# A fused attention chain on eight cores: first weights alone, first stacks in halves, and a new order of events

## The chip, the cores and the metric

The program runs on all 8 NeuronCores of one Trainium2 chip (two dies of four cores). Each core computes two of the 16 images from start to end; the cores exchange nothing. The time is the device time of the slowest core, in microseconds (us). A comparison goes by the median of several executions.

## The reference

Four blocks follow each other on x of shape [16, 256, 32, 32], all in float32 (cut to what is computed):

```python
# 1: for each of the 128 reduced channels an attention over the 32 rows of the image
Q, K, V = (conv1x1(x, w, b).reshape(b * 128, 32, 32) for w in (Wq, Wk, Wv))
y = einsum('gij,gjn->gin', softmax(einsum('gik,gjk->gij', Q, K)), V)
x = batch_norm(conv1x1(y, Wr, br)) + x
# 2: attention over the 1024 pixels, 8 heads of 32 channels
q, k, v = split(w_qkv @ group_norm(x, 32 groups))
weight = softmax(q^T k * 32**-0.5)
x = x + w_proj @ (weight applied to v) + b_proj
# 3: linear attention
xn = group_norm(x, 16 groups); k, v = split(kv_w @ xn + kv_b)
q = softmax(k, channels) * 256**-0.5; k = softmax(k, pixels)
out = einsum('bde,bdn->ben', einsum('bdn,ben->bde', k, v), q)
x = xn + out_w @ gelu(group_norm(out)) + out_b
# 4: up by 2 (12 taps), leaky_relu(0.2) * sqrt(2), down by 2 (12 taps), rows and columns apart
```

## The kernel before, in words

A core holds an image as [128 partitions, 2 channel tiles, 1024 pixels]. The work is cut into named events, "l0ka.1" for instance: block 1's keys, first half of the pixels, of image 1. Tables (`FIRST`, `AHEAD`, `PERIOD`, `TAIL`, lines 69 to 133) give one order of all events. Every engine walks the same order (`walk`) and does its own share of each event; semaphores join the engines. So an event's place in the table sets its place on each queue: PE (TensorE), DVE (VectorE), ACT (ScalarE), POOL (GpSimd) and SP (which only issues DMAs). `BANK` says which of the eight PSUM banks an event's product fills and `BANK_FREED` what must have read that bank before.

Block 2 is the largest part. The order has three stages around it:

- **Front** (`FIRST`, `AHEAD`): block 1 of both images, its attention as 64 products of 32x32 for each half ("corr" for the scores, "av" for the values), then for image 0 the norm and the products q0, k0, q1, k1, v. A value of q and k is split into a high and a low part, `hi1` and `lo1` (two fp32r numbers), and DMAs stack three copies of 32 rows on top of each other: `qs` holds (hi, lo, hi) and `ks` (hi, hi, lo) for each head, 96 rows, so that one fp32r product gives the full sum. Six DMAs of 128 KB make a head. `stack_part` (line 481) issues them, from SP, from POOL and, for the keys of head 0, from ACT.
- **Period** (`PERIOD`): 2 images x 32 steps x 2 pairs of heads. A half-step has two logits (L1216, 128x512) with their exponentials on ACT (L1049), and every second one the products with the values (L1263). Beside them run products for the maxima of later queries (L1238) and their reductions on DVE (L796): the lead is 10 half-steps before the first logits and grows by one every second half-step. The maximum of each query is turned (`rowmax`), laid by DMA into row 96 of `qs`, and so subtracted inside the product. The first unit goes by pairs: heads 0 and 1 through all eight key tiles, then heads 2 and 3. POOL sums the exponentials. Between the half-steps stand events of the other blocks, of this image and of the other.
- **Tail** (`TAIL`): what is left of blocks 3 and 4 of both images. "hu" and "hd" are the upsampling and downsampling products of block 4 (L1490, L1500), "wd" its last product (L1510), with transposes on DVE (L926, L931) and the leaky relu on ACT (L1119).

`hi1` and `lo1` have room for one pair of q and k of four heads. The event q1a.0 (queries of heads 4 to 7) overwrites them, so its copy on ACT (`high`) waits for all stacks of heads 0 to 3. At the start SP issues the image and then all weights, image 1 among them (L500, L551), and ACT the first weights `wq0`, the vectors and the identity (L1029); the first product waits for all three of `early`.

## Time and profile before

| | us |
|---|---|
| median of 3 runs | 511.48 (511.03 to 534.75) |
| the profiled execution | 508.49 |
| its span, slowest core (core 7) | 506.7 |
| spans of the eight cores | 503.4 to 506.7 |
| PE busy, share of the span | 462.9, 91% |
| DVE, ACT, POOL busy | 327.7, 230.7, 244.6 |

The span runs from a core's first to its last instruction. Page and rows are core 7's unless they say otherwise. PE's busy time is modelled from pipelined records, so that a full column says that PE was never waiting long, not that it ran at its peak. A product of fp32 operands appears as two records.

### The profile page before, as it was taken

The numbers are of one execution on the slowest core, as the hardware profiler recorded it, in microseconds if no ns is written. First come the engines' busy times: TensorE is split into PE (matmuls) and PEld (weight loads), VectorE is DVE, ScalarE is ACT, GpSimd is POOL, SyncE is SP. The second block draws the span as 40 slices with busy tenths as digits, with TensorE's granted clock in tenths as the row PEclk, the third lists the DMA queues.
The fourth block names the chain that finished last, engine by engine and source line by source line (L and its number), as shares of the span: only waits on it lengthen the run. The fifth ranks groups of instructions, "written<-read, shape, count | busy, mean of one in ns | idle before, by whom it ended". The sixth has DMA issues, their size and how long they took to land.

```text
span 506.7 us, 7796 instructions; the slowest of 8 cores (503.4 to 506.7 us)
## 1 busy us (share of the span) xinstructions
PE 462.9 (91%) x3093; PEld 235.3 (46%) x3093; DVE 327.7 (65%) x571; ACT 230.7 (46%) x407; POOL 244.6 (48%) x121
## 2 busy tenths in 40 slices
PE   0989896999999999999999999999999899996794
PEld 0464652744434545544445564444565345662330
DVE  0266844977787996677776967994202698664484
ACT  1311221154446565566554555656885414563141
POOL 6000030067839959949779569599698000000000
PEclk9977897899999999999999999999999999999798
DMA  8500046500500004600360000000000000011002
GB/s 212 179 4 1 3 100 153 124 2 0 124 3 1 2 0 107 144 2 1 89 161 1 1 1 1 3 0 3 0 1 1 1 0 1 0 43 41 0 1 83
DMA packets 10068, 20.20 MB, mean 40 GB/s; under 512 B 2288, under 2 KB 3312, under 8 KB 10032
## 3 DMA queue, kind: packets, MB, share of 16 engines
q1 hardware_dynamic: 9024, 17.65, 13.4%
q0 software_dynamic: 432, 1.18, 1.0%
q10 hardware_dynamic: 576, 0.87, 0.7%
q8 instruction: 24, 0.39, 0.3%
q14 instruction: 12, 0.10, 0.1%
HBM read 4.95 MB, written 2.10 MB: 14 GB/s over the span
## 4 chain that ended last, share of the span: by engine, by line
PE 68%; DVE 14%; issue 10%; DMA 3%; ACT 2%; SPq 2%; POOL 0%; ACTq 0%; POOLq 0%
PE ps L1187 22%; PE ps L1216 13%; PE ps L1263 13%; PE ps L1238 10%; DVE mxh L796 5%; DMA ident<-in_ident 2%; DVE st L674 1%; PE ps L1490 1%; PE ps L1447 1%; PE ps L1273 1%; PE ps L1276 1%; SPq L487 1%; PE ps L1479 1%; PE ps L1363 1%; PE ps L1375 1%
## 5 line engine op out<-in xcount | busy, mean ns | idle before, releaser
L593 POOL TENSOR_TENSOR acc<-acc,prob 128x1024 f32<-128x1024 f32 x81 | 189.8, 2376 | 9.1 <-ACT prob L1049 7.7
L1049 ACT ACTIVATE prob<-ps 128x512 f32<-128x512 f32 x256 | 140.2, 595 | 88.0 <-PE ps L1216 83.0
L796 DVE TENSOR_REDUCE mxh<-ps 128x1 f32<-128x512 f32 x256 | 159.8, 680 | 30.3 <-PE ps L1238 29.7
L1216 PE MATMUL ps<-qs,ks 97*128 97x512 f32 x256 | 117.1, 468 | 1.0 <-ACT prob L1049 0.5
L1238 PE MATMUL ps<-ks,qs 96*128 96x512 f32 x256 | 102.7, 414 | 3.2 <-DVE mxh L796 1.5
L1216 PEld LDWEIGHTS ps<-qs,ks 97*128 97x128 f32 x256 | 47.7, 188 | 69.4 <-ACT prob L1049 52.3
L1263 PE MATMUL ps<-prob,vo 128*32 128x512 f32 x512 | 74.9, 604 | 1.3 <-ACT prob L1049 1.3
L586 POOL TENSOR_TENSOR acc<-prob 128x1024 f32<-128x1024 f32 x16 | 37.7, 2371 | 75.3 <-ACT prob L1049 67.9
L602 POOL TENSOR_TENSOR rstd<-gve,minus_half 128x2 f32<-128x2 f32 x6 | 4.2, 697 | 124.0 <-DVE gve L704 124.0
L1238 PEld LDWEIGHTS ps<-ks,qs 96*128 96x128 f32 x256 | 48.6, 190 | 24.7 <-DVE mxh L796 15.4
L1187 PE MATMUL ps<-stream,wq 128*128 128x512 f32 x48 | 26.3, 705 | 11.4 <-DMA ident<-in_ident 11.4
L1187 PE MATMUL ps<-xn,wqk 128*128 128x512 f32 x64 | 34.8, 683 | 0.5 <-DVE k L748 0.3
L1119 ACT ACTIVATE u<-ps 128x1024 f32<-128x1024 f32 x16 | 15.6, 1023 | 34.8 <-PE ps L1490 31.3
L1187 PE MATMUL ps<-wkv,xn 128*128 128x256 f32 x128 | 29.8, 382 | 0.4 <-ACT xn L1099 0.4
L1078 ACT ACTIVATE hi<-ps,vec 128x512 fp32r<-128x512 f32 x16 | 11.0, 688 | 37.8 <-PE ps L1187 23.5
L1187 PEld LDWEIGHTS ps<-wkv,xn 128*128 128x128 f32 x128 | 23.9, 190 | 6.6 <-issue 2.9
L1263 PEld LDWEIGHTS ps<-prob,vo 128*32 128x32 f32 x512 | 11.8, 108 | 28.5 <-issue 24.8
L785 DVE SCALAR_TENSOR_TENSOR lo<-ps,vec,hi 128x512 fp32r<-128x512 f32 x16 | 11.9, 741 | 16.7 <-ACT hi L1078 16.7
L1187 PEld LDWEIGHTS ps<-stream,wq 128*128 128x128 f32 x48 | 10.4, 224 | 24.0 <-issue 12.4
L1187 PEld LDWEIGHTS ps<-xn,wqk 128*128 128x128 f32 x64 | 13.6, 220 | 14.4 <-issue 12.0
L1187 PE MATMUL ps<-qe,wo 128*128 128x512 f32 x32 | 15.7, 649 | 5.0 <-ACT qe L1168 5.0
L1490 PE MATMUL ps<-qe,up_m 64*128 64x512 f32 x64 | 16.1, 614 | 0.6 <-DVE qe L918 0.6
(150 smaller groups left out, 482.3 us busy)
## 6 DMA issues: line engine op xcount, KB each, us to landing
qs<-hi SPq DMA_DIRECT2D x28, 128.0 KB, 2.4
ks<-hi SPq DMA_DIRECT2D x28, 128.0 KB, 2.3
stream<-in_x SPq DMA_DIRECT2D x4, 512.0 KB, 10.1
out<-xn SPq DMA_DIRECT2D x4, 512.0 KB, 2.6
qs<-lo SPq DMA_DIRECT2D x14, 128.0 KB, 2.4
ks<-lo SPq DMA_DIRECT2D x14, 128.0 KB, 2.3
wqk<-in_wqk SPq DMA_DIRECT2D x1, 512.0 KB, 7.4
wkv<-in_wkv SPq DMA_DIRECT2D x1, 512.0 KB, 9.9
```

What stands on the lines that cost most here:

```text
L586: pool.tensor_tensor(acc[:, total, :], prob[:, before // 2 % PROBS, was, :], prob[:, now, heads, :], ALU.add).then_inc(add_ok.sem, 1)
L593: pool.tensor_tensor(acc[:, total, :], acc[:, total, :], prob[:, now, heads, :], ALU.add)\
L785: dve.scalar_tensor_tensor(out=lo1[:, part, at], in0=ps[:, bank, :], scalar=v("b_qk", k), in1=hi1[:, part, at].bitcast(F32), op0=ALU.add, ...
L796: dve.tensor_reduce(mxh[:, k, e:e + 1], ps[:, max_bank(b, at), :], AX_X, ALU.max, negate=True).then_inc(max_ok.sem, 1)
L1049: act.activation(prob[:, at % PROBS, h, :], ps[:, k % 2, :], ACT.Exp).then_inc(p_ok.sem, 1)
L1078: act.activation(hi1[:, part, hf * HALF:(hf + 1) * HALF], ps[:, bank, :], ACT.Identity, bias=v("b_qk", k)).then_inc(hi1_ok.sem, 1)
L1119: act.activation(u2[i][:, q // 2, q % 2, :, :].rearrange("p a n -> p (a n)"), both(bank), ACT.Prelu, alpha=SLOPE).then_inc(u2_ok.sem, 1)
L1187: ins = pe.matmul(dst, lhsT, rhs, start=(n == 0), stop=(n == len(pairs) - 1))
L1216: pe.matmul(ps[:, k % 2, :], ks[0:STACK + 1, (u // 2) * Q4 + head, s * P:(s + 1) * P], qs[0:STACK + 1, u, head, :], start=True, stop=True) ...
L1238: pe.matmul(ps[:, max_bank(b, k), :], qs[0:STACK, u, head, tile * P:(tile + 1) * P], ks[0:STACK, (u // 2) * Q4 + head, e * HALF:(e + 1) * ...
L1263: ins = pe.matmul(ps[DH * head:DH * head + DH, 4, :], vo[:, tile, (u // 2) * Q4 + head, :], prob[:, (b * STEPS + n) % PROBS, h, :], start= ...
L1490: ins = pe.matmul(ps[:, bank + a, :], up_m[at, :], u1[i][at, half, p * HALF:(p + 1) * HALF], start=True, stop=True)
```

## The change

1. **First weights alone.** `wq0` has a semaphore of its own, `wq_in`. PE's first product waits for it and for the image's first half, no longer for the vectors and the identity; those are waited for at the first product that reads the identity.
2. **Loads for the image.** SP issues the two halves of image 0, waits until they have landed, and only then image 1 and the other weights.
3. **Small products in runs of 16.** The events "corr" and "av" are cut in four (`QUARTERS`): "corr0.0", "corr0x.0", "corr0y.0", "corr0z.0" have 16 products each and can stand apart in the order.
4. **Second half of the first queries last.** Image 0's events come as q0a, k0a, k0b, q0b. The queries of heads 0 to 3 are stacked in two halves of 64 KB (`first_queries`). The first half goes right after q0a for heads 0 and 1; the keys, with the first half of heads 2 and 3, after k0b; the second half after q0b, onto semaphores `late_stack`, which PE awaits at unit 1 and ACT at q1a.0.
5. **Norms.** The last step of the norm that ran half on DVE, half on ACT runs on ACT alone for image 1 in block 2 and image 0 in block 3.
6. **New order.** All tables are new (`FIRST`, `AHEAD`, `PERIOD`, `TAIL`, `BANK`, `BANK_FREED`); a line or two of each stands below.

```diff
 FIRST = (
-    "flipq.0", "flipk.0", "l0qa.0", "l0qb.0", "flipv.0", "soft0a.0", "soft0b.0", "soft2a.0", "l0ka.0", "l0kb.0",
+    "l0qa.0", "flipq.0", "l0qb.0", "l0ka.0", "l0kb.0", "flipk.0", "l0va.0", "l0vb.0", "soft1.0", "corr0.0",
 ...
 AHEAD = {
-    1: ("q1b.0",), 4: ("k1a.0",), 7: ("joinf.0", "v0a.0", "v0b.0"), 8: ("rowmaxf.0",), 9: ("v1a.0",),
+    0: ("av1z.1",), 1: ("y0b.1",), 2: ("q1a.0", "q1b.0"), 5: ("k1a.0", "v0a.0"), 7: ("joinf.0", "v0b.0"),
+    8: ("rowmaxf.0", "y0t.1", "k1b.0"), 9: ("v1a.0", "wr0a.1"),
 ...
+        def first_queries(engine, half, h, signals):
+            for r, of in enumerate((hi1, lo1, hi1)):
+                engine.dma_start(qs[DH * r:DH * r + DH, half, h, :].bitcast(F32),
+                                 of[DH * h:DH * h + DH, 0, half * HALF:(half + 1) * HALF].bitcast(F32))\
+                    .then_inc(signals.sem, 16)
 ...
+                if event == "q0a.0":
+                    sp.wait_ge(hi1_ok.sem, hi1_ok(0, 1))
+                    sp.wait_ge(lo1_ok.sem, lo1_ok(0, 1))
+                    first_queries(sp, 0, 0, stack_ok[0])
+                elif name in ("q0b", "q1b", "k0b", "k1b"):
                     if event == "q0b.0":
-                        stack(0, 0, 0, (0,))
+                        sp.wait_ge(hi1_ok.sem, hi1_ok(0, 4))
+                        sp.wait_ge(lo1_ok.sem, lo1_ok(0, 4))
+                        for h in (0, 2):
+                            first_queries(sp, 1, h, late_stack[h])
                     elif event == "k0b.0":
-                        stack(0, 0, 1, (1,))
-                        for part in range(2):
-                            stack_part(sp, 0, part, 2, stack_ok[2])
+                        sp.wait_ge(hi1_ok.sem, hi1_ok(0, 3))
+                        sp.wait_ge(lo1_ok.sem, lo1_ok(0, 3))
+                        stack_part(sp, 0, 1, 1, stack_ok[1])
+                        first_queries(sp, 0, 2, stack_ok[2])
+                        stack_part(sp, 0, 1, 2, stack_ok[2])
 ...
             load(0)
-            for n, (dst, src) in enumerate(loads):
+            sp.wait_ge(x_in[0][1].sem, x_in[0][1](0, 1))
+            load(1)
+            for dst, src in loads:
                 sp.dma_start(dst[tuple(slice(None) for _ in dst.shape)], src).then_inc(consts_in.sem, 16)
-                if n == 4:
-                    load(1)
 ...
+            def stack_third():
+                pool.wait_ge(stack_ok[0].sem, stacked(0, 0))
+                pool.wait_ge(hi1_ok.sem, hi1_ok(0, 3))
+                pool.wait_ge(lo1_ok.sem, lo1_ok(0, 3))
+                first_queries(pool, 0, 3, pool_stack[3])
+                stack_part(pool, 0, 1, 3, pool_stack[3])
+            def stack_late():
                 pool.wait_ge(hi1_ok.sem, hi1_ok(0, 4))
                 pool.wait_ge(lo1_ok.sem, lo1_ok(0, 4))
-                stack_part(pool, 0, 1, 3, pool_stack[3])
+                for h in (1, 3):
+                    first_queries(pool, 1, h, late_stack[h])
 ...
+                        for h in range(Q4):
+                            act.wait_ge(late_stack[h].sem, 3 * 16)
 ...
-                act.activation(dst[:, 1, :], src[:, 1, :], ACT.Identity, scale=ga[:, n, 1:2], bias=gb[:, n, 1:2])\
-                    .then_inc(ok.sem, 1)
+                for ct in range(0 if n + i == 1 else 1, CT):
+                    act.activation(dst[:, ct, :], src[:, ct, :], ACT.Identity, scale=ga[:, n, ct:ct + 1],
+                                   bias=gb[:, n, ct:ct + 1]).then_inc(ok.sem, 1)
 ...
-            pe.wait_ge(early_in.sem, 16 * len(early))
+            pe.wait_ge(wq_in.sem, 16)
```

How the tables move instructions is shown at three places. The first is PE between block 1's first products and the products of the small attention of image 0 (L1363 and L1375 before, L1430 and L1445 in the change, are the 32x32 products; `ident` x `ident` is the one-column product that opens a bank). Before:

```order
L1187 MATMUL ps<-stream,wq 128x512 [waits x_in10]
L1187 MATMUL ps<-stream,wq 128x512
L1353 MATMUL ps<-ident 128x1 [waits tr0,l0_sb]
L1363 MATMUL ps<-kT_0,qT_0 32x32 x64
L1353 MATMUL ps<-ident 128x1 [waits l0_sb]
L1363 MATMUL ps<-kT_0,qT_0 32x32 x64
L1187 MATMUL ps<-stream,wq 128x512 [waits x_in11,l0_sb]
L1187 MATMUL ps<-stream,wq 128x512
L1353 MATMUL ps<-ident 128x1 [waits pT0_ok,tr0,l0_sb]
L1375 MATMUL ps<-vT_0,xn 32x32 x64
L1353 MATMUL ps<-ident 128x1 [waits l0_sb]
L1375 MATMUL ps<-vT_0,xn 32x32 x64
```

and now:

```order
L1417 MATMUL ps<-ident 128x1 [waits early_in,tr0,l0_sb]
L1430 MATMUL ps<-kT_0,qT_0 32x32 x64
L1417 MATMUL ps<-ident 128x1 [waits early_in]
L1430 MATMUL ps<-kT_0,qT_0 32x32 x64
L1247 MATMUL ps<-stream,wq 128x512 [waits x_in10,l0_sb]
L1247 MATMUL ps<-stream,wq 128x512
L1247 MATMUL ps<-stream,wq 128x512 [waits x_in11,l0_sb]
L1247 MATMUL ps<-stream,wq 128x512
L1417 MATMUL ps<-ident 128x1 [waits pT0_ok,tr0,l0_sb]
L1445 MATMUL ps<-vT_0,xn 32x32 x64
L1247 MATMUL ps<-stream,wq 128x512 [waits l0_sb]
L1247 MATMUL ps<-stream,wq 128x512
```

Image 1's first queries (`x_in10`, event l0qa.1) no longer stand ahead of the scores but behind them, and two products of image 1 (l0ka.1) stand between the first half of the values and the second, which follows this piece. The quarters stand side by side here: 64 products in a row, as before.

The second place is PE at the first maxima (L1300) of image 0:

```order
L1445 MATMUL ps<-t_0,k_0 32x32 x48
L1300 MATMUL ps<-ks,qs 128x512 [waits stack_ok0]
L1300 MATMUL ps<-ks,qs 128x512
L1445 MATMUL ps<-t_0,k_0 32x32 x16
L1300 MATMUL ps<-ks,qs 128x512 [waits pool_stack1,stack_ok1]
L1300 MATMUL ps<-ks,qs 128x512 x3
L1247 MATMUL ps<-xn,wqk 128x512 [waits y0_ok]
```

where before stood

```order
L1375 MATMUL ps<-t_0,k_0 32x32 x64
L1187 MATMUL ps<-xn,wqk 128x512 [waits y0_ok]
L1187 MATMUL ps<-xn,wqk 128x512
L1238 MATMUL ps<-ks,qs 128x512 [waits stack_ok0]
L1238 MATMUL ps<-ks,qs 128x512
L1238 MATMUL ps<-ks,qs 128x512 [waits pool_stack1,stack_ok1]
```

Six products for maxima now come ahead of q1a.0 (`xn,wqk`); before, q1a.0 came ahead of all of them. This is the one place where a run of small products is cut. On DVE six reductions stand ahead of q1a.0's low part, where none stood.

The third place is PE in the tail, at the third norm of image 1 (`mv,avg`). Before, nothing stood between it and the products that wait for the gelu (`g2_ok`):

```order
L1187 MATMUL ps<-k_1,ctx 128x512
L1187 MATMUL ps<-k_1,ctx 128x512 [waits qc_ok]
L1187 MATMUL ps<-k_1,ctx 128x512
L1200 MATMUL ps<-mv,avg 128x4 [waits gn_v2,qc_ok]
L1187 MATMUL ps<-qe,wo 128x512 [waits g2_ok,qc_ok]
L1187 MATMUL ps<-qe,wo 128x512
```

and now hu13.0, hd11.0 and wd1.0 of image 0 do:

```order
L1561 MATMUL ps<-qe,up_m 128x512 [waits qc_ok]
L1561 MATMUL ps<-qe,up_m 128x512
L1260 MATMUL ps<-mv,avg 128x4 [waits gn_v2]
L1571 MATMUL ps<-u_0,dn_m 32x512 [waits u2_ok,o2_ok]
L1571 MATMUL ps<-u_0,dn_m 32x512 x7
L1581 MATMUL ps<-k_0,dn_m 32x512 [waits d1_ok,ctx_ok,o2_ok]
L1581 MATMUL ps<-k_0,dn_m 32x512 x7
L1247 MATMUL ps<-qe,wo 128x512 [waits g2_ok]
```

These three moved from ahead of the context and query products of image 1 to behind them.

## Rows read from the trace of the kernel before

**Rows 1.** Busy time by stage: PE, PEld, DVE, ACT, POOL, then granted clock, DMA share, GB/s

```profile
11.42:61.40 49.98, 45.33 (x846) 27.55 (x846) 29.50 (x59) 10.44 (x14) 1.62 (x3) 0.84 0.19 56
61.40:102.05 40.65, 34.66 (x358) 20.62 (x358) 24.77 (x37) 7.43 (x11) 4.88 (x9) 0.82 0.49 118
102.05:391.80 289.75, 287.31 (x1385) 140.83 (x1385) 199.58 (x356) 167.20 (x315) 228.71 (x99) 1.00 0.12 28
391.80:463.50 71.70, 68.55 (x348) 36.99 (x344) 49.19 (x84) 31.90 (x55) 1.39 (x2) 1.00 0.02 8
```

**Rows 2.** DMAs of the first us: size, us from issue to landing

```profile
wq<-in_wq ACTq DMA_DIRECT2D x1, 384.0 KB, 6.9
stream<-in_x SPq DMA_DIRECT2D x1, 512.0 KB, 8.7
```

**Rows 3.** PE's timeline in the front: start, duration, operation, count, idle before

```profile
11.42 13.69 PE L1187 MATMUL ps<-stream,wq 128*128 128x512 f32 x28 [11.42 <-DMA ident<-in_ident]
25.16 2.03 PE L1363 MATMUL ps<-kT,qT 32*32 32x32 f32 x128
40.80 5.78 PE L1187 MATMUL ps<-stream,wq 128*128 128x512 f32 x8
46.41 3.60 PE L1187 MATMUL ps<-qT,wr 128*128 128x512 f32 x8
53.28 0.95 PE L1436 MATMUL ps<-vec,wp 128*128 128x1 f32 x8
61.41 9.26 PE L1187 MATMUL ps<-xn,wqk 128*128 128x512 f32 x16 [0.32 <-DVE k L748]
```

**Rows 4.** A stretch at the lower clock, columns as in rows 1

```profile
41.00:45.00 4.00, 4.00 (x5) 1.65 (x6) 3.86 (x14) 0.38 (x1) 0.00 (x0) 0.50 0.00 0
```

**Rows 5.** Timelines of DVE, SP, POOL and ACT at the first stacks

```profile
68.72 0.74 SPq L489 DMA_DIRECT2D qs<-hi  x1
71.43 0.75 DVE L785 SCALAR_TENSOR_TENSOR lo<-ps,vec,hi 128x512 fp32r<-128x512 f32 x1 [0.72 <-ACT hi L1078]
73.76 0.49 POOL L487 DMA_DIRECT2D ks<-lo  x1
74.04 2.10 ACTq L487 DMA_DIRECT2D ks<-lo  x1
85.52 1.52 ACT L1078 ACTIVATE hi<-ps,vec 128x512 fp32r<-128x512 f32 x2 [14.12 <-DMA ks<-lo]
```

**Rows 6.** DMA issues of 68 to 86 us, the last keys of POOL and ACT

```profile
ks<-lo POOLq DMA_DIRECT2D x1, 128.0 KB, 8.4
ks<-lo ACTq DMA_DIRECT2D x1, 128.0 KB, 9.3
```

**Rows 7.** Timelines of PE and DVE from the stacks to the first logits

```profile
78.96 0.42 PE L1375 MATMUL ps<-t,k 32*32 32x32 f32 x11 [3.77 <-issue]
86.91 2.47 DVE L796 TENSOR_REDUCE mxh<-ps 128x1 f32<-128x512 f32 x4
98.41 0.17 DVE L810 TENSOR_REDUCE stat<-mxh 128x8 fp32r<-128x16 f32 x1
102.05 0.50 PE L1216 MATMUL ps<-qs,ks 97*128 97x512 f32 x1 [0.40 <-DMA qs<-srow]
```

**Rows 8.** Chain of waits at a norm in the period: start, duration, instruction

```profile
184.31 1.25 ACT xn L1099
```

**Rows 9.** PE's timeline: a late reduction in the period

```profile
331.95 0.50 PE L1238 MATMUL ps<-ks,qs 96*128 96x512 f32 x1 [0.67 <-DVE mxh L796]
```

**Rows 10.** PE's timeline in the tail

```profile
436.11 1.99 PE L1490 MATMUL ps<-qe,up_m 64*128 64x512 f32 x8
454.94 1.09 PE L1510 MATMUL ps<-k,dn_m 64*32 64x512 f32 x16
466.48 0.36 PE L1200 MATMUL ps<-mv,avg 128*128 128x4 f32 x2 [3.00 <-DVE mv L691]
471.84 8.72 PE L1187 MATMUL ps<-qe,wo 128*128 128x512 f32 x16 [5.00 <-ACT qe L1168]
```

169 lines of the change are left out of this document (92 added, 77 removed), and 110 rows, old and new, of tables (BANK, FIRST, PERIOD, TAIL).

## The prediction

> **What bounds the kernel now.** I read the spans and clocks of the cores first (no core stands apart: 503.4 to 506.7 us), then the busy time by stage, then each engine's timeline at the edges of the stages. The stages are in [rows 1]. In the period, 102.05 to 391.80, PE is busy 287.31 of 289.75 us at granted clock 1.00: PE's own work sets it, and only work taken out of it, or a new wait put into it, changes its length. The start of the tail is nearly the same, 68.55 of 71.70 us. What can be won lies at the edges. In the front PE waits 11.42 us for the first loads [rows 3], has a mean clock of 0.84 and 0.82 [rows 1], and ends on the stacks: the copy of q1a.0 waits 14.12 us for the last DMA of heads 0 to 3 [rows 5], and only behind it DVE takes the maxima that the first logits at 102.05 need [rows 7]. In the tail PE waits 3.00 us at the third norm of image 1 and 5.00 us for the gelu [rows 10].
>
> **The sum** is made against the profiled execution (508.49 us, span 506.7); the median shown, 511.48, is 3.0 us longer, and I move it by the same difference. I follow the critical chain of the front in absolute times of the trace.
>
> *First product.* It waited for the last of three loads on ACT's queue. Now it needs the weights, landed at 0.73 + 6.9 = 7.6 us, and the image's first half, landed at 0.73 + 8.7 = 9.4 with the other weights' loads beside it [rows 2]. With those held back I take 8.8. Bounds: 9.4 (no help from the quieter queues) and 7.6. Gain 2.6 us (2.0 to 3.8). The wait that SP takes in exchange delays image 1 and the weights by some 8 us: image 1 is first read some 27 us in, the other weights at wr0a.0, so I cost it at nothing; without that cover a load that took 10 us would stop PE.
>
> *Scores.* Before, they began 13.7 us after the first product [rows 3], with 28 records ahead of them. Four records (l0qa.1) leave, 1.7 us, but ACT's copy of the last values, 0.7 us and its signal, is no longer hidden behind them: 12.9 us, so 21.7.
>
> *To block 1's output (wr0a.0).* Before 46.41. The scores take 5.6 us as before, to 27.3: the quarters stand side by side, so cutting them costs and gives nothing there. Then PE has four pairs of products of image 1 (6.9 us at the high clock) and two runs for the values (4.2). Clock: at 41 to 45 it stood at 0.50 [rows 4], the lower level of 1.2 GHz, after the small products, and the eight records at 40.80 took 5.78 us where the eight at 46.41 took 3.60 [rows 3]. Twice as many large products as before now fall between the small ones. I add 5.2 us (bounds: 0, if the clock holds; 6.9, if all four pairs run at half speed), which gives 43.8 us, gain 2.6.
>
> *To q0a.0.* Before 15.0 us later (61.41). The bias products, 0.95 us, have left this stretch, and DVE's chain of norm and softmax stays: 14.4, so 58.2, gain 3.2. The slow start of q0a to q0b (9.26 us for 16 records [rows 3]) I leave as it is.
>
> *Stacks.* Before, SP's first stack was issued at 68.72 and ACT could go on at 85.52 [rows 5]: 16.8 us for 24 DMAs of 128 KB, 3.1 MB, some 190 GB/s, all three queues running full. Now 0.4 MB (first halves of heads 0 and 1) goes 4.7 us after q0a.0 begins, at 63; the keys follow once three of the four halves have a low part, at 67.4 (before at 72.2, [rows 5]); 2.75 MB remain, 14.5 us at that rate, to 82. Two things stretch it: ACT's three issues took until 76.14 [rows 5], 3.9 us, and q0b's copy now stands behind them on ACT's queue, so its low part and the late halves start at 71 to 72.5; and POOL waits for head 0's six DMAs before it issues its twelve. I take 84.5 for the low part of q1a.0, before 86.24. Bounds 79.5 and 92.5.
> For head 0's keys, ACT's last one landed 9.3 us after its issue [rows 6] while SP and POOL had a backlog. With POOL held back I take 73 to 75.
> By the Trainium skill ("DMA: Bandwidth & Descriptors", Queues, rings and completion order), each DMA engine takes turns between the queue rows that have work, packet by packet. By that, head 0's 0.4 MB beside one other queue would be through in 0.8 MB at 190 GB/s, 4 us and landing, at about 72; the rows alone give up to 78. The sum does not hang on it, as the next step shows.
>
> *Maxima and first logits.* Before: 16 reductions at 0.6 us and two low parts lay between q1a.0's low part and the join, 12.2 us. Now six reductions and y0b (4.3 us) fit ahead of it if head 0 is there by 80; ten are left, with two low parts and the product k1a.0 between: 9 us, join at 93.5, gain 4.9. A stall for instructions like the 3.77 us at 78.96 [rows 7] would be covered here. Behind the join PE has more to do than before: k1b.0 (1.7), v1a.0 and wr0a.1 (0.9), and y0t.1 (2.0) on DVE ahead of that. The maxima's row would be ready 3.6 us after the join as before [rows 7]; PE's queue takes 5.3. First logits at 98.8, **gain 3.2 us**.
>
> *Period.* k1b.0 and wr0a.1 have left it (2.6 us), the bias has entered (0.95): −1.6. The maxima over k2 move behind the last reduction, which removes the 0.67 us of [rows 9]. Against it, both norms now take ACT two passes of 1.25 us [rows 8] where DVE did one beside it: the exponentials queue behind them, and PE, whose next event needs the result, waits about 0.8 us more each time (bounds 0 and 2.5). Sum **−0.7 us**. The new waits `late_stack` at unit 1 stand 10 half-steps behind the landing: nothing.
>
> *Tail.* hu13.0 (half of 1.99), hd11.0 and wd1.0 (1.0 each [rows 10]) leave PE's full queue ahead of the third norm of image 1 and go into its 8 us of waiting: −3.1, of which hu11.0 gives nothing back, since kk0.1 waits for the second norm anyway and loses about 1 us of cover; a wait of 0.8 us for DVE goes too: −2.5 by my count. wd1.0 waits for DVE's transposes, which stand behind the norm's factors, and ends 0.4 us after the gelu. The slow clock behind the gap (8.72 us for 16 records [rows 10], 6.9 at full) I leave. At the end hu13.1 stands ahead of wd0.1, which shortens the wait for its copy by 0.5. Sum **−2.6 us** (−0.5 to −4.5).
>
> Together −6.5 us: span 500.2, profiled execution 502.0, median **505.0 us**.
>
> **The rivals.** Two per cent, 10.2 us, is about what a measurement of this kernel tells from no change.
>
> *The front keeps everything (chance 0.23).* First product at 7.6, no slow clock between the small products, so q0a.0 at 53.7 and the stacks through by 78.5. For: on core 7 the stretch at 41 to 45 cost 2.3 us only, and PE has fewer gaps there now. Against: 0.50 has followed every phase of small products. First logits at 94.3, gain 7.8; with 0.7 and 3.5 in the tail −12, **499.5 us**.
>
> *POOL's queue ends last (chance 0.12), slower than before.* POOL's second batch waits for all six stacks of head 0. POOL's nine DMAs before were freed by the same low part as SP's first at 68.72, and the last landed at 73.76 + 8.4 = 82.2 [rows 5, 6]: 13 us. If head 0 lands only 11 us after 67.4 (ACT's did, at 83.3 after 72.2), the twelve DMAs, 1.0 MB, end at 91.4, q1a.0's low part is at 92.5, join 101.5, first logits 107: +5.0, against −0.7 and −2.6, +1.7, **513.2 us**. It decides from a landing of head 0 after about 73.5. Against: SP would have POOL's bandwidth meanwhile.
>
> *The new waits eat it (chance 0.15).* Both norms cost PE their full 2.5 us (+3.4 over my count) and the tail gives 0.5 only, since the chain stats, norm, gelu is not shorter: −3.2 + 2.7 − 0.5, −1.0, **510.5 us**.
>
> *The change does not do what it says.* The runs of 16 stand apart in one place only, so that part may do nothing; it carries no term of mine.
>
> **How the numbers follow.** The forecast has 0.50; its own range is 501 to 509. The range that leaves out no more than 2 in 10 takes in part of the first rival and the second: 498 to 513. Faster by over 2% (under 501.3) holds most of the first rival and a little of the forecast's lower edge, 0.27; slower by over 2% (over 521.7) needs a wait that I have not seen, 0.03; within 2% 0.70.
>
> **What would show it.** In the changed kernel's profile: PE's first product at 8.5 to 9.1; block 1's output products at 43 to 45 with clock 0.50 ahead of them; the copy of q1a.0 released by a DMA at 82 to 84; first logits at 97 to 100; in the period PE over 99% busy apart from one wait below 1 us at each of the two norms on ACT; in the tail three products between 464 and 472 less the shift, and a wait for the gelu below 2 us. The forecast is wrong if PE's queue, and not the stacks, is late at q1a.0, or if the period's 289.75 us move by more than 2.

## The result, and the profile after

| | before | changed |
|---|---|---|
| median, us | 511.25 (509.52 to 534.75, 4 runs) | 497.88 (497.09 to 513.85, 4 runs) |
| the profiled execution | 508.49 | 497.93 |
| its span, slowest core | 506.7 (core 7) | 496.1 (core 6) |
| PE busy, share of the span | 462.9, 91% | 461.6, 93% |

The ratio is 0.974 (95% interval 0.971 to 0.977): faster, by 13.4 us between the medians and 10.6 us between the profiled executions. I had said 505.0 with a range from 498 to 513 and gave "within 2%" a chance of 0.70. The time lies 7.1 us below the forecast and just outside the range, and the gain is over 2%.

On some chips and in some executions a core or a die ran at a lower clock; the comparisons and the stage lengths below leave those executions and cores out.

The stages of the changed kernel, core 6, columns as in [rows 1]: first product to q0a.0, to the first logits, to the last logits, to the products behind the gelu of image 1, to the end.

```profile
8.24:56.79 48.55, 43.54 (x838) 25.76 (x839) 29.84 (x58) 10.55 (x14) 1.62 (x3) 0.95 0.27 78
56.79:97.68 40.89, 37.43 (x363) 23.52 (x364) 24.77 (x38) 7.90 (x12) 7.57 (x15) 0.81 0.49 117
97.68:385.96 288.28, 286.25 (x1393) 142.19 (x1391) 200.26 (x358) 169.57 (x317) 228.97 (x99) 1.00 0.12 28
385.96:461.81 75.85, 68.53 (x347) 36.23 (x343) 51.40 (x98) 35.52 (x58) 2.08 (x3) 0.97 0.02 8
461.81:496.10 34.29, 25.82 (x167) 9.40 (x160) 22.17 (x21) 7.76 (x8) 0.00 (x0) 0.90 0.11 46
```

The kernel before, cut at the same events (core 7; the period of [rows 1] was cut 1.4 us ahead of the last logits, here it runs up to them):

```profile
102.05:393.20 291.15, 288.71 (x1388) 141.51 (x1389) 199.58 (x356) 167.48 (x315) 228.71 (x99) 1.00 0.12 28
393.20:471.84 78.64, 67.51 (x345) 36.64 (x343) 52.74 (x100) 35.96 (x58) 2.08 (x3) 0.98 0.04 14
471.84:506.70 34.86, 26.70 (x160) 9.02 (x160) 21.09 (x20) 7.87 (x8) 0.00 (x0) 0.89 0.08 31
```

So of the 10.6 us between the spans 4.4 are won before the first logits (102.05 to 97.68), 2.9 in the period, 2.8 from the last logits to the gelu's products, and 0.6 behind them. The granted clock from the first product to q0a.0 is 0.95, where it was 0.84 [rows 1].

The front in the changed kernel, PE's timeline of core 6, to be held against [rows 3]:

```profile
8.24 13.42 PE L1247 MATMUL ps<-stream,wq 128*128 128x512 f32 x24 [8.24 <-DMA stream<-in_x]
22.75 2.09 PE L1430 MATMUL ps<-kT,qT 32*32 32x32 f32 x128
28.21 5.12 PE L1247 MATMUL ps<-stream,wq 128*128 128x512 f32 x8
35.31 1.98 PE L1247 MATMUL ps<-stream,wq 128*128 128x512 f32 x4
39.27 1.98 PE L1247 MATMUL ps<-stream,wq 128*128 128x512 f32 x4
42.44 3.67 PE L1247 MATMUL ps<-qT,wr 128*128 128x512 f32 x8 [1.19 <-DVE qT L826]
56.79 9.72 PE L1247 MATMUL ps<-xn,wqk 128*128 128x512 f32 x16 [0.56 <-ACT xn L1159]
```

Only the eight records behind the scores are slow (5.12 us). The pairs at 35.31 and 39.27, between and behind the two halves of the values, take 1.98 us for four, the speed of a granted clock of 1.00, the upper level of 2.4 GHz. Where the eight at 40.80 in [rows 3] were still slow, PE now waits 1.19 us for DVE.

The stacks and the join, ACT, POOL and DVE of core 6:

```profile
66.22 1.47 ACTq L516 DMA_DIRECT2D ks<-hi  x2
72.27 0.50 POOL L524 DMA_DIRECT2D qs<-hi  x1 [7.82 <-DMA ks<-lo]
82.78 1.27 ACT L1137 ACTIVATE hi<-ps,vec 128x512 fp32r<-128x512 f32 x2 [13.43 <-DMA qs<-hi]
83.50 1.41 DVE L842 SCALAR_TENSOR_TENSOR lo<-ps,vec,hi 128x512 fp32r<-128x512 f32 x2 [5.60 <-ACT hi L1137]
92.51 0.17 DVE L867 TENSOR_REDUCE stat<-mxh 128x8 fp32r<-128x16 f32 x1
```

ACT issues the first keys of head 0 at 66.22, and POOL, which waits for them, goes on at 72.27: head 0 has landed by 72. The copy of q1a.0 is still released by the last stack, at 82.78 instead of 85.52 [rows 5], and the join comes at 92.51 instead of 98.41 [rows 7].

The third norm and the gelu of image 1, PE's and ACT's rows, to be held against [rows 10]:

```profile
454.98 0.39 PE L1260 MATMUL ps<-mv,avg 128*128 128x4 f32 x2 [1.85 <-DVE mv L748]
455.30 1.09 PE L1571 MATMUL ps<-u,dn_m 64*32 64x512 f32 x16
459.92 1.96 PE L1581 MATMUL ps<-k,dn_m 64*32 64x512 f32 x16 [3.53 <-DVE k L983]
461.81 8.51 PE L1247 MATMUL ps<-qe,wo 128*128 128x512 f32 x16
457.86 2.37 ACT L1228 ACTIVATE qe<-qe,gb,ga 128x1024 f32<-128x1024 f32 x2 [2.35 <-DVE gb L780]
```

The wait of 3.00 + 5.00 us has become 1.85 + 3.53, and the gelu (over at 460.23) is no longer what PE waits for: wd1.0 behind DVE's transposes is.

### The profile page after: what moved, and what is told of

It is laid out like the page before. It is cut to its first block, busy times and chain, and to the rows that moved or that the text cites. A ratio compares the mean times of both kernels' runs of the same rounds, so it can differ in the third digit from the quotient of the medians.

```text
span 496.1 us, 7823 instructions; the slowest of 8 cores (491.9 to 496.1 us)
## 1 busy us (share of the span) xinstructions
PE 461.6 (93%) x3093; PEld 237.1 (48%) x3093; DVE 328.4 (66%) x569; ACT 232.8 (47%) x409; POOL 247.5 (50%) x127
## 3 DMA queue, kind: packets, MB, share of 16 engines
q1 hardware_dynamic: 9120, 17.65, 13.9%
## 4 chain that ended last, share of the span: by engine, by line
PE 73%; DVE 10%; issue 10%; SPq 2%; DMA 2%; ACT 2%; POOLq 0%; POOL 0%; ACTq 0%; DVEq 0%
PE ps L1247 24%; PE ps L1276 15%; PE ps L1325 14%; PE ps L1300 11%; DVE mxh L853 2%; SPq L524 2%; PE ps L1561 2%; DMA stream<-in_x 1%; PE ps L1518 1%; PE ps L1335 1%; PE ps L1338 1%; DVE k L983 1%; ACT xn L1159 1%; DVE st L731 1%; DVE qe L975 1%
## 5 line engine op out<-in xcount | busy, mean ns | idle before, releaser
L1300 PE MATMUL ps<-ks,qs 96*128 96x512 f32 x256 | 102.7, 417 | 0.9
L1300 PEld LDWEIGHTS ps<-ks,qs 96*128 96x128 f32 x256 | 48.9, 193 | 19.6 <-DVE mxh L853 10.2
L1247 PEld LDWEIGHTS ps<-wv,xn 128*128 128x128 f32 x128 | 16.6, 206 | 2.2 <-DVE lo L842 0.8
```

Source lines behind the costliest of these rows:

```text
L1247: ins = pe.matmul(dst, lhsT, rhs, start=(n == 0), stop=(n == len(pairs) - 1))
L1300: pe.matmul(ps[:, max_bank(b, k), :], qs[0:STACK, u, head, tile * P:(tile + 1) * P], ks[0:STACK, (u // 2) * Q4 + head, e * HALF:(e + 1) * ...
```

## The experiments

Stage lengths below are means over the cores of the profiled execution, cut at the same events as above: "head" is first product to q0a.0, "stacks" q0a.0 to the first logits, then the period, "tail" to the gelu's products, and "end" to PE's last product.

| kernel | first product | head | stacks | period | tail | end |
|---|---|---|---|---|---|---|
| before | 10.82 | 50.15 | 39.55 | 291.19 | 78.66 | 30.50 |
| changed | 8.25 | 48.32 | 39.09 | 288.31 | 75.87 | 29.63 |
| changed, again | 8.59 | 47.67 | 38.53 | 288.29 | 75.85 | 29.79 |
| changed, third | 8.51 | 47.94 | 38.79 | 288.28 | 75.86 | 29.75 |

The changed kernel repeats the means of its period and tail to 0.03 us, so that what an edit does there can be read off one profile; the head scatters by half a microsecond and the stacks by as much. "By the mean spans" means: each kernel's mean span over cores and executions is set against that of the kernel before in its own session. Where a run moves events, the PSUM banks of events around them and what frees these banks (`BANK`, `BANK_FREED`) were laid out anew as well; the diffs below leave that out.

**The same kernel again** (no edit).

> The changed kernel once more, for the size of the gain. The profiled executions differ by 10.6 us (508.49 and 497.93), the medians by 13.4. If the 3.0 us by which I lifted the median over the profiled execution is scatter from one execution to the next, the changed kernel stays at 497.1 to 498.0 and the kernel before spreads over 508.5 to 511.5, so that the gain is 11 to 13 us. If each kernel has a fixed distance between a profiled execution and a plain one, that distance is 3 us for the kernel before and 0 here in every pair.

495.8 to 497.7 us against 510.3 to 513.4 for the kernel before in the same session: ratio 0.971 (0.968 to 0.973), 14.8 us between the means. Over 14 executions of the kernel before, the mean span of the cores is 506.9 us and the slowest core stands 3.1 above it; the changed kernel has 493.5 and 1.7. The lowest mean clock of any core is 0.939 before and 0.964 now. The profiled execution of the kernel before, with a mean of 505.3 and its slowest core 1.4 above, was a lucky one. Scatter, then, and the changed kernel has less of it. Nor does profiling seem to shorten an execution: in the run of the kernel before with parts 1 and 2 (below) the profiled one has a mean span of 503.7, all ten together 503.8.

**The start undone** (parts 1 and 2).

```diff
             pe.wait_ge(wq_in.sem, 16)
+            pe.wait_ge(early_in.sem, 16 * len(early))
...
-            sp.wait_ge(x_in[0][1].sem, x_in[0][1](0, 1))
-            load(1)
-            for dst, src in loads:
+            for n, (dst, src) in enumerate(loads):
                 sp.dma_start(...)
+                if n == 4:
+                    load(1)
```

> The changed kernel with its parts 1 and 2 undone: PE's first product waits for the vectors and the identity too, and the loads are issued in the order of the kernel before, without SP's wait. Theory (the front is one chain, and what the first product gains arrives at the first logits whole): first product at 10 to 11.6 us on the cores, 2.6 later than now, first logits 2.6 later (mean over the cores 98.2 instead of 95.7), time +2.6. Rival (the stacks or PE's queue at q1a.0 set the end of the front): first logits less than 1 us later. Second rival (the loads also speed or slow what comes later): more than 4 us.

First product 11.18 on the mean of the cores, head 47.94, stacks 38.76, the rest unchanged to 0.03; 500.2 us in the mean against 497.0, +3.2 (+2.6 by the mean spans). What is lost at the first product, 2.6 to 2.9, arrives at the end whole.

**Only SP's wait undone** (the second hunk above without the first).

> The changed kernel with part 2 alone undone: the weights still alone on their semaphore, but SP issues the image's halves and then all other loads without its wait. If holding back the other loads is what lands the image early, the first product stands at 9.4 (the landing of the image beside the other loads in the kernel before), 1.1 later than now, and the time is 1.1 longer. If the semaphore alone does it, the first product stays at 8.2 and the time is the same within 0.3. First logits follow the first product in either case by my theory.

First product 9.13, 0.5 to 0.9 later than in the changed kernel; time 497.5, +0.4. Neither case as I had put it: holding the other loads back is worth half a microsecond, and the semaphore for the weights alone the other two.

**The kernel before with parts 1 and 2 alone.**

> The kernel before with parts 1 and 2 alone, its order as it was. First product at 8.3 on the mean of the cores instead of 10.8. Theory (one chain): first logits and end 2.5 us earlier. Rival (the order of the kernel before ties up the front: its PE reads image 1 earlier, at 22 to 25 us, and that image now lands later by the wait of SP): PE waits for image 1 ahead of the scores, and the gain is under 1.5 us.

First product 8.55, head 50.0, stacks 39.54, time 508.7 in the mean against 511.8: −3.1 us, ratio 0.994 (0.991 to 0.996). The new start is worth 3 us on either side, and PE does not wait for image 1. This profile also shows the scatter: on cores 2 and 6 the tail takes 80.3 us, on the other six 78.6. PE's clock on core 2, and then on core 0, behind the last logits:

```profile
395.00:400.00 5.00, 5.00 (x19) 1.67 (x12) 2.40 (x7) 2.85 (x3) 0.46 (x1) 0.75 0.01 3
395.00:400.00 5.00, 5.00 (x13) 2.16 (x12) 3.27 (x6) 2.48 (x3) 0.00 (x0) 1.00 0.00 0
```

On core 2 (core 6 does the same) the clock fell there (0.75 in the mean of the window, 0.50 in part of it) after PE's wait of 1.28 us for an exponential; core 0 had the same wait and kept 1.00.

**The norms half on DVE again** (part 5 undone).

```diff
-                for ct in range(0 if n + i == 1 else 1, CT):
+                for ct in range(1, CT):
...
-                    if i == 0:
-                        apply_norm(0, xn1, stream[i], xn1_ok)
+                    apply_norm(0, xn1, stream[i], xn1_ok)
```

> The changed kernel with part 5 alone undone: the last step of both norms again half on DVE, half on ACT. My prediction's term (PE waits 0.8 us longer at each of the two norms, 1.6 in all, for ACT's two passes) would make the period, first to last logits, 286.7 us instead of 288.29 and the time 1.6 us shorter. Theory now: PE's idle time ahead of the norm's users was 0.16 us in both kernels, so both passes are covered by the other events in the order; period 288.3 within 0.3 and time the same within 0.5.

Period 287.62 on the mean, −0.67; time 497.4 (its mean span is 13.9 us below that of the kernel before in the session, the changed kernel's was 13.5 below in its own). Between my old term (1.6) and the new theory (nothing): ACT's second passes cost 0.67 us together; PE's idle time in the period falls by 0.47 without them.

**k1b.0 and wr0a.1 back in the period.**

```diff
-    8: ("rowmaxf.0", "y0t.1", "k1b.0"), 9: ("v1a.0", "wr0a.1"),
+    8: ("rowmaxf.0", "y0t.1"), 9: ("v1a.0",),
...
-        3: ("join0.0",), 5: ("rowmax0.0",), 9: ("wr0b.1",),
+        3: ("wr0a.1", "join0.0"), 5: ("rowmax0.0",), 9: ("k1b.0", "wr0b.1"),
```

> The changed kernel with k1b.0 and wr0a.1 back in the period (after half-steps 9 and 3). They are 1.7 and 0.9 us of PE. If the period is PE's own work, it grows by 2.6 to 290.9 us. If PE's queue behind the join sets the first logits (5.17 us on the slowest core in the changed kernel, 3.6 us before), the first logits come 1.5 us earlier; together +1.1 us. Rival (the place is free in front of the first logits since PE waits there for the row anyway): first logits the same, time +2.6. Second rival (new waits in the period for k1b.0's low part on DVE): more than +3.

Period 290.52, +2.2; stacks 37.57, −1.1 to −1.5; time +1.9 by the mean spans (11.6 and 13.5 us below the kernel before), while the stages of the profile add up to +0.7 to +1.1. PE's timeline on core 6 at the first logits:

```profile
97.27 0.50 PE L1470 MATMUL ps<-qs,ks 97*128 97x512 f32 x1 [0.34 <-DMA qs<-srow]
```

Here PE waits for the row again, as in [rows 7]; in the changed kernel PE's own queue reached the first logits 5.17 us behind the join, with no wait. The two events cost about a microsecond there and save 2.2.

**hu13.0, hd11.0 and wd1.0 back ahead of the third norm.**

```diff
-    ..., "hu12.0", "ctx0a.1", "ctx1a.1", "qn1.1", ..., "qT1a.1", ...
-    "stats3b.1", "hu13.0", "norm3a.1", "norm3b.1", "hd11.0", "wd1.0", "z0a.1", ...
+    ..., "hu12.0", "hu13.0", "ctx0a.1", "ctx1a.1", "hd11.0", "qn1.1", ..., "qT1a.1", "wd1.0", ...
+    "stats3b.1", "norm3a.1", "norm3b.1", "z0a.1", ...
```

> The changed kernel with hu13.0, hd11.0 and wd1.0 back ahead of the third norm of image 1. From the last logits to the products behind the gelu 75.85 us now, 78.66 before. My prediction's term makes it 75.85 + 2.5 = 78.4. Second question, the clock: the executions of the kernel before have cores with a mean granted clock down to 0.939 (14 executions, mean span 506.9, slowest 3.1 us above the mean), those of the changed kernel none below 0.964 (slowest 1.7 above). If PE's long wait for the gelu (8 us in two pieces) makes that scatter, it comes back here: clocks under 0.955 on some cores and an end behind the gelu over 30.5 us instead of 29.7, time +4. If it comes from other stages, the clocks stay above 0.96 and the time is +2.5.

Tail 77.55, +1.7; end 30.84, +1.1; time +3.4 by the mean spans (10.0 and 13.5 us below the kernel before), 2.8 of it in these two stages. The long wait is back on PE of core 7:

```profile
456.82 0.35 PE L1407 MATMUL ps<-mv,avg 128*128 128x4 f32 x2 [3.00 <-DVE mv L895]
462.17 10.04 PE L1394 MATMUL ps<-qe,wo 128*128 128x512 f32 x16 [5.00 <-ACT qe L1375]
```

Whether the scatter comes back is not shown. The lowest clocks of single cores are 0.950 to 0.956, but the kernel of the next run, in the same session and with the tail as changed, has 0.952 to 0.955 too; and the slowest core stands 2.1 above the mean, between the 1.7 and 2.3 of the three other kernels of the session. In the profile itself four cores have an end of 31.2 to 32.2 us, where the three others have one such core or none.

**The two halves of the values side by side.**

```diff
-    "av0x.0", "y0t.0", "av0y.0", "av0z.0", "flipk.1", "l0ka.1", "av1.0", "av1x.0", "av1y.0", "av1z.0", "l0kb.1",
+    "av0x.0", "y0t.0", "av0y.0", "av0z.0", "flipk.1", "av1.0", "av1x.0", "av1y.0", "av1z.0", "l0ka.1", "l0kb.1",
```

> The changed kernel with the two products of l0ka.1 moved from between the first and second half of image 0's values to behind them, so that 256 small products stand in a row as in the kernel before. Theory (the products between them hold the clock): the granted clock falls to 0.50 behind the values, the 8 products behind take 5.5 to 6 us instead of 3.96, block 1's output products start at 44 instead of 42.2 on the mean, first logits and time +1.5. Rival (the clock's fall comes from the scores, and the order of the values does nothing): clock 1.00 there, output products at 41.5 to 42.3, time the same or 0.5 us shorter, since the turn on DVE is covered by more products.

PE's timeline on core 6, the run of values and what follows:

```profile
38.06 1.32 PE L1445 MATMUL ps<-vT,xn 32*32 32x32 f32 x78 [0.66 <-issue]
39.30 5.40 PE L1247 MATMUL ps<-stream,wq 128*128 128x512 f32 x8
```

The eight records take 5.40 us instead of 3.96, the granted clock from 40 to 42 us is 0.50, the lower level of 1.2 GHz, and the stall for instructions of [rows 7] is back in small. Head 50.67, +1.7 to +1.9 beside the other kernels of the session (48.8 to 49.0), stacks 39.62, up to +0.9; time 499.8, +2.2 by the mean spans (11.2 and 13.5 us below the kernel before). The clock is at 0.50 in this place on all eight cores, and on none in the three other kernels of the session. The theory holds, and up to block 1's output products so does its price: they start at 44.2 on the mean, 1.4 later behind the first product than in the other kernels of the session, for 1.5 foreseen. The rest of the 2.2 us arises behind them: 0.4 us more up to q0a.0, where all eight cores stand at 0.81 for about four of the microseconds from 50 to 56 and the other kernels at 1.00, and up to 0.9 in the stacks, for which no cause is shown.

**Whole stacks** (part 4 undone; the events come as q0a, q0b, k0a, k0b and are stacked as in the kernel before).

```diff
-                    first_queries(sp, 0, 0, stack_ok[0])
...
-                        stack_part(sp, 0, 1, 1, stack_ok[1])
-                        first_queries(sp, 0, 2, stack_ok[2])
-                        stack_part(sp, 0, 1, 2, stack_ok[2])
+                        stack(0, 0, 1, (1,))
+                        for part in range(2):
+                            stack_part(sp, 0, part, 2, stack_ok[2])
```

> The changed kernel with part 4 undone: q0a, q0b, k0a, k0b in this order, whole stacks of 128 KB, issued as in the kernel before, the order of all else as changed. From q0a.0 to the first logits it is 39.1 us on the mean of the cores in the changed kernel, 39.5 before. Theory A (the last stack sets q1a.0's copy, and the bytes are the same): the copy waits to within 1 us of the same time, but the six maxima of heads 0 and 1 cannot be taken ahead of it, since head 0 lands at 78 to 80 instead of 72, so that the join is 1 to 3 us later and the time +1 to +3. Theory B (PE's and DVE's queues behind q1a.0 have slack): the time is the same within 0.7.

Stacks 42.16, +3.1 to +3.6; head, period and tail as in the changed kernel. Half of the cores have an end of 32.4 to 32.7 us on this chip, with a granted clock of 0.81 in it, the others 29.3 to 29.9. The time, 503.1 in the mean, has no fair partner on this chip and is not used. PE and ACT of core 1:

```profile
75.83 1.22 PE L1422 MATMUL ps<-ks,qs 96*128 96x512 f32 x2 [7.43 <-DMA ks<-lo]
82.36 0.69 ACT L1261 ACTIVATE hi<-ps,vec 128x512 fp32r<-128x512 f32 x1 [17.20 <-PE ps L1371]
```

PE stands for 7.43 us before its first maximum, with q1a.0 in the queue behind it; the copy of q1a.0 is then released by PE, not by a stack. The new order, with six maxima ahead of q1a.0, is 2.6 us worse than the old one (42.16 against 39.55) as long as head 0 lands late, and 0.5 to 1.0 better once part 4 lets it land at 72.

**Without POOL's wait for head 0.**

```diff
             def stack_third():
-                pool.wait_ge(stack_ok[0].sem, stacked(0, 0))
```

> The changed kernel without POOL's wait for head 0's stacks ahead of its second batch; POOL then issues at 66.5 instead of 72.3 us. Theory (bandwidth decides, 3.1 MB in all): head 0 lands at 75 to 78 instead of 72, the last stack lands at the same time or up to 1 us earlier, first logits within 0.7 of the changed kernel's. Rival (POOL's queue ended last, as my prediction's second case had it): the copy of q1a.0 comes 3 us earlier and the time falls by 2 or more.

Stacks 38.53 on four cores, the same as before the edit. On three of them the landing of head 0's keys is in the trace: 7.7 to 8.8 us behind ACT's first issue of them, where the changed kernel has 4.9 to 6.5, and at 73.2 to 74.6 us, earlier than the theory had it. On seven of the eight cores the copy of q1a.0 is now released by PE, so the stacks are through a little earlier, but the first logits do not come earlier. Nothing here speaks for the rival of my prediction in which POOL's queue ends last.

**wd1.0 behind the gelu's products.**

```diff
-    ..., "norm3b.1", "hd11.0", "wd1.0", "z0a.1", ..., "wu00.1", "wu01.1", "hu00.1", "zt1.1", ...
+    ..., "norm3b.1", "hd11.0", "z0a.1", ..., "wu00.1", "wu01.1", "zt1.1", "wd1.0", "hu00.1", ...
```

> The changed kernel with wd1.0 moved from ahead of the products that wait for the gelu to behind wu01.1 of image 1. Now PE waits 3.53 us for wd1.0's transposes on DVE and starts the products behind the gelu at 461.81 on the slowest core, while the gelu ends at 460.23. Theory (wd1.0, not the gelu, is the last wait): from last logits to those products 74.4 us instead of 75.85; 1.0 us of wd1.0 goes partly into a wait of 0.59 us behind wu01.1, so the time is 0.9 to 1.1 us shorter. Rival (the clock is at 0.50 behind a longer gap, and wd1.0 in its new place delays the transposes of image 1 on DVE): the end is 1 us or more longer, and the time is the same or longer.

Tail 74.32, −1.53 as the theory has it. The end is compared with the kernel of the run with whole stacks, whose tail is the changed one and which ran on the same chip: 31.6 to 32.5 us here on cores 4 to 7, 29.3 to 29.9 there on cores 0 to 3, 2.6 us more on the mean (on cores 0 and 1 here and 4 to 7 there the granted clock was 0.81 in a part of it). First line: this kernel, core 5. Second: the one with whole stacks, the same core.

```profile
457.39 9.97 PE L1394 MATMUL ps<-qe,wo 128*128 128x512 f32 x16 [3.43 <-ACT qe L1375]
461.17 8.59 PE L1371 MATMUL ps<-qe,wo 128*128 128x512 f32 x16
```

The same 16 records take 1.4 us more, and 1.1 more on the mean of the cores (9.5 against 8.4); another 1.0 is wd1.0 itself, which found no wait to hide in. Where wd1.0 is in the wait the clock stands at 0.50 until about 464, 2.8 us behind the start of these records; here until about 463, 5.7 us behind it. That fits a recovery that starts with wd1.0's products and, without them, only with the gelu's. The rival was right, and the theory counted only the wait: 1.5 us are won and 2.1 to 2.6 lost. The executions themselves, 510.2 to 512.5 us, are no measure of it on this chip.

**The kernel before, profiled again** (no edit).

> The kernel before, profiled a second time. In the 14 undisturbed plain executions its mean span over the cores is 506.9 us, in the profiled one 505.3, and the slowest core is 3.1 us above the mean instead of 1.4. If the profiled execution on which my sum rests was a lucky one, this profile has cores on which a stage is longer than on others by the granted clock: from the last logits to the products behind the gelu 80.3 us on some instead of 78.6 (as on 2 of 8 cores of the kernel before with the new loads), and an end behind the gelu of up to 32.6. If the profiler itself shortens the execution, the stages are 78.6 and 30.5 on all cores again.

Inconclusive. This chip ran the kernel before at 519 to 528 us, half of its cores with a period of 303 to 306. On cores 2 to 5, with the usual period, the tail is 78.6 to 78.8 on all and the end 30.5, 31.5, 34.8 and 33.5: the end scatters too, but none of these four shows the 80.3 (core 1, whose period is 303.5, does).

**The kernel before with the three products of the tail moved as the change does.**

```diff
-    ..., "hu12.0", "kmax0.1", "hu13.0", "vv2.1", ..., "kexp1.1", "hd11.0", "ctx0a.1", ..., "qT1a.1", "wd1.0", ...
-    ..., "o21b.1", "norm3a.1", "norm3b.1", "z0a.1", ...
+    ..., "hu12.0", "kmax0.1", "vv2.1", ..., "kexp1.1", "ctx0a.1", ..., "qT1a.1", ...
+    ..., "o21b.1", "hu13.0", "norm3a.1", "norm3b.1", "hd11.0", "wd1.0", "z0a.1", ...
```

> The kernel before with hu13.0, hd11.0 and wd1.0 alone moved into the waits at the third norm and the gelu of image 1, as the change does. Theory (these three are the tail's gain and half the scatter): last logits to the products behind the gelu 76.9 us instead of 78.66, end behind the gelu 29.7 instead of 30.5, time 3 us shorter than the kernel before (2.9 were lost when they were put back in the changed kernel), lowest clock of a core 0.945 and more. Rival (the other moves of the tail's order matter as much): less than 1.5 us shorter.

Tail 78.94 to 78.96 on three of four cores, +0.3 instead of −1.8, and 80.56 on core 5; end 30.2 to 30.4, −0.3. The times of this chip, 524.1 to 526.8 against 519.0 to 526.1 for the kernel before, show no gain either. The theory fell. First line: the kernel before, core 7. The others: this kernel, core 1.

```profile
440.84 0.41 PE L1421 MATMUL ps<-ident,cmx 128*128 128x128 f32 x2 [0.82 <-DVE cmx L870]
438.17 0.41 PE L1569 MATMUL ps<-ident,cmx 128*128 128x128 f32 x2 [1.65 <-DVE cmx L1017]
443.25 7.19 PE L1595 MATMUL ps<-v,k 128*128 128x257 f32 x32 [0.62 <-ACT k L1305]
462.69 0.36 PE L1347 MATMUL ps<-mv,avg 128*128 128x4 f32 x2 [1.94 <-DVE mv L838]
```

In the old order the three products were cover for waits further up, for the maxima over the keys above all. Taken away, they leave 1.65 us of waiting there instead of 0.82, and 0.62 where none was. In the changed kernel the product of the key maxima, at 429.35, has no wait ahead of it: wd0.0 and hu11.0 now stand there as cover, so the three are not missed.

**hu12.0 moved as well, norms half on DVE.**

```diff
-    ..., "kexp1.1", "hu12.0", "ctx0a.1", ..., "stats3b.1", "hu13.0", "norm3a.1", ...
+    ..., "kexp1.1", "ctx0a.1", ..., "stats3b.1", "hu12.0", "hu13.0", "norm3a.1", ...
```

> A candidate: the changed kernel with hu12.0 too moved behind the query products, next to hu13.0, into the 1.85 us wait ahead of the third norm, and the norms half on DVE again. hu12.0 takes 1.0 us out of PE's full queue, the norms gave 0.4 to 0.7. Theory: from last logits to the products behind the gelu 74.9 us instead of 75.85, period 287.6, time 1.5 us shorter than the changed kernel. Rival (ACT's second leaky relu there delays the gelu by 1 us, or PE's shorter queue only lengthens the wait): 0 to 0.6 us shorter.

Tail 75.77, −0.08, which is what the rival had: the wait at the norm falls from 1.85 to 0.99 us, and a new one stands where hu12.0 was.

```profile
447.08 3.72 PE L1666 MATMUL ps<-v,k 128*128 128x257 f32 x16 [0.95 <-ACT v L1297]
```

So the changed kernel's tail has no full queue left to take work from. Its first stages ran long on this chip, which granted 0.81 at most for the first 150 us and more, and are not compared.

**Large products between the two runs of image 1's scores.**

```diff
-    "wr0a.0", ..., "l0va.1", "l0vb.1", "flipv.1", "norm1a.0", "corr0.1", ..., "norm1b.0", "corr1.1", ..., "q0a.0",
+    "wr0a.0", ..., "l0va.1", "norm1a.0", "corr0.1", ..., "norm1b.0", "l0vb.1", "flipv.1", "corr1.1", ...,
+    "soft0a.1", "q0a.0", "k0a.0", "k0b.0", "soft0b.1", "soft1.1", "q0b.0", "soft2a.1", ...
```

> A candidate and a test of the clock: the changed kernel with the large products of l0vb.1 between the first and the second run of 128 small products of image 1's scores (before, both products of image 1's values stood ahead of the norm), and the softmax of image 1 behind the first low parts on DVE. In the changed kernel the clock is at 0.50 behind the two runs and the 16 records of q0a to k0b and q0b take 9.72 us instead of 6.9. If large products between the runs hold the clock, as they do at the values (3.4 us were lost from the first product to the first logits when they were moved away), the 16 records take 7 to 7.5 us, q0a.0 starts 0.6 us later, the first stacks and the first logits come 1 us earlier, time -1. If one run of 128 suffices for the fall, the records take 9.7 as now and the time is 0.6 us longer. What the kernel leaves: PE's wait for all six copies of image 1 ahead of its scores, which is cut to five.

On the same chip as the kernel above, whose stacks took 41.89, they take 46.80: 4.9 us lost, 4.2 in the time (517.6 against 513.4 in the mean). PE of core 2:

```profile
59.12 6.59 PE L1394 MATMUL ps<-xn,wqk 128*128 128x512 f32 x12
68.60 3.37 PE L1394 MATMUL ps<-xn,wqk 128*128 128x512 f32 x4 [2.89 <-DVE k L952]
75.00 0.42 PE L1564 MATMUL ps<-ident 128*128 128x1 f32 x2 [3.03 <-DVE k L957]
```

The granted clock is 0.81, that chip's highest there, through the first twelve records, where it was 0.50 in the kernel above; but my order put two waits for DVE ahead of the first maxima.

**The changed kernel on a full-clock chip, and the candidate repaired.**

> The changed kernel on the chip of the candidate beside it, for its stages. From the rows so far: scores to block 1's output products 19.5 to 20.2 us, from there to q0a.0 14.36, to the first logits 38.5 to 39.1, period 288.3, to the products behind the gelu 75.85, where the chip grants the full clock; the 16 records of the first queries and keys at 0.50, 9.7 us.

497.1 to 497.7 us, all stages as expected (table above). Beside it, with both subtractions ahead of q0a.0 and the norms half on DVE:

```diff
-    "soft0a.1", "q0a.0", "k0a.0", "k0b.0", "soft0b.1", "soft1.1", "q0b.0", "soft2a.1", ...
+    "soft0a.1", "soft0b.1", "q0a.0", "soft1.1", "k0a.0", "soft2a.1", "k0b.0", "soft2b.1", "q0b.0", ...
```

> A candidate: the norms half on DVE (0.67 us less in the period), and the clock test of the scores again, now with the softmax of image 1 not behind the low parts. The first try held the clock (0.81, that chip's upper level there, instead of 0.50 during q0a to k0b: 12 records in 6.59 us) but lost 5 us on it, since PE's q0b.0 waited 2.89 us for the second subtraction of the maxima on DVE, and the values of image 1 another 3.03 us, ahead of the first maxima. Now both subtractions stand ahead of the first low part. Theory: q0a.0 0.6 us later, low part of q0a.0 0.5 later, those of k0a.0 and k0b.0 0.5 to 1 earlier, q1a.0's copy 0.5 to 1 earlier, first logits 0.5 to 1 earlier, time 1.2 to 1.7 us shorter than the changed kernel beside it. Rival (the norm of image 0 on the one side and the stacks on the other leave nothing between them to win, and DVE's transpose in front of the low parts costs more than the clock gives): first logits up to 2 us later, time +1.

PE of core 4:

```profile
55.13 3.39 PE L1394 MATMUL ps<-stream,wq 128*128 128x512 f32 x4
60.53 7.13 PE L1394 MATMUL ps<-xn,wqk 128*128 128x512 f32 x16
```

The 16 records take 7.13 us instead of 9.72, at a granted clock of 1.00, and the stacks 37.05 instead of 38.79. But the pair between the runs is slow itself (3.39 us for four records, granted clock 0.58 there, behind one run of 128 small products and 2.78 us of waiting ahead of it): q0a.0 comes 1.5 us later behind block 1's output products, not 0.6, and 0.5 more went into a later start of those products. Mean span 492.9 against 493.7, of which the norms are 0.7; median 497.4 against 497.4. The theory's mechanism is there, its gain is spent on the way. No version beats the changed kernel by more than the runs can tell.

## Why the prediction was wrong

Step by step, on the slowest core of each profile and, where it differs, on the mean of the cores.

- **First product.** 8.8 predicted, 8.24 measured, inside the bounds (though not within the 8.5 to 9.1 of my sign); gain 3.2 (2.6 on the mean). The new start was called worth its full time at the end, and is.
- **Scores.** Predicted at 21.7, measured 22.44 to 22.75: PE waits 0.78 us for the copy of the last values, as that step had it; the path from the first product was 13.8 us on the mean instead of 12.9.
- **To block 1's output: the term for the clock was mis-sized.** I added 5.2 us, as if the products between small ones ran slow. Measured: only the pair of events behind the scores did (5.12 us instead of 3.6, so 1.5). Those between the two halves of the values held the clock; moved away, they cost 2.2 us. wr0a.0 came at 42.44, bound by DVE's turn (1.19 us) and no longer by the clock: neither the start at 43 to 45 nor the 0.50 ahead of it, my sign, was there. My terms also add up to 43.6 and not 43.8, and the large records between the scores and wr0a.0 are 16 instead of 12, not twice as many. I was wrong to let the order of the products cost and give nothing. The quarters no run undid; in the rows the scores take 5.5 us as against 5.6, so nothing shows of them there.
- **To q0a.0.** 14.4 predicted, 14.35 measured, with the slow q0a to q0b left in it as said.
- **Stacks.** Low part of q1a.0 at 84.5, measured 83.50; head 0 at 73 to 75, measured 72. By the Trainium skill ("DMA: Bandwidth & Descriptors", Queues, rings and completion order), each DMA engine takes turns between the queue rows that have work; my estimate by that was about 72. The landing is there, but the agreement is in part luck: ACT issued the first keys at 66.22, 1.2 us ahead of my 67.4, and they took 5.8 us to land, where the estimate had 4.6 and my 73 to 75 had 5.6 to 7.6. The stage as a whole was right at "gives nothing" by the sum, but for a reason that I had only half: part 4 repairs 3.3 us that the new order would have cost.
- **Join and first logits.** Join 92.51 (93.5), then 5.17 us of PE's own queue (5.3). First logits 97.68, gain 4.4 instead of 3.2; on the mean 4.8.
- **Period: mis-sized by 2.2 us.** −0.7 predicted, −2.87 measured, so that my own sign (the period moves by more than 2) calls the forecast wrong. The norms cost 0.67 instead of 1.6. Moving k1b.0 and wr0a.1 is worth 2.2 (I had 2.6). PE's idle time in the period is 2.0 us instead of 2.4 on the mean of the cores, although the norms add 0.47 to it, so the other waits fell by 0.9. With the bias products in, that makes −2.2 +0.95 +0.67 −0.9, about −1.5. Some 1.4 us of the gain are not taken apart: the new table's order within the period was not undone piece by piece.
- **Tail.** −2.6 predicted, −2.8 and −0.6 measured. The count was nearly right and the mechanism was not the whole of it: the three products alone bring nothing in the old order. wd1.0 ends 1.6 us behind the gelu instead of the 0.4 that I gave. My terms there do not add up as written either: −3.1, +1 and −0.8 make −2.9 and not −2.5.
- **From the profiled execution to the median: mis-sized by 3.0 us.** I carried the distance of 3.0 us over to the changed kernel. It was scatter between cores and executions: the profiled execution had a mean span 1.6 below the usual 506.9 and its slowest core 1.7 less above the mean than usual (1.4 instead of 3.1). The changed kernel has 1.7 there. Its first profiled execution, 497.93, is as long as its median.

The miss in the median, 7.1 us, is 4.1 in the sum (1.2 front, 2.2 period, 0.8 tail) and 3.0 in the last step. My rival "the front keeps everything" came nearest in time (499.5) and has the wrong place: its front gave 7.8 us, the real one 4.4.

**What stays open.** Which stage makes the scatter of the kernel before. One part shows in the traces. PE's wait at the last logits, in the kernel before (core 7) and in the changed one (core 6):

```profile
395.52 1.07 PE L1263 MATMUL ps<-prob,vo 128*32 128x512 f32 x8 [1.28 <-ACT prob L1049]
387.64 1.06 PE L1325 MATMUL ps<-prob,vo 128*32 128x512 f32 x8 [0.82 <-ACT prob L1106]
```

In the four profiles with the old order the granted clock fell to 0.50 some 4 us behind the last logits on four of 32 cores, each of which lost 1.5 to 1.7 us in the tail; in the fifteen profiles with the new order, whose wait there is 0.8 us, it did so on none of 120. That the shorter wait is the reason is likely but not shown, since no run changed this wait alone. The end scatters in both orders: 30.5 to 34.8 us on one chip with the old one, and 31.2 to 31.3 instead of 29.1 to 30.0 on one or two of eight cores of each profile of the changed kernel.
